# Attention stage: first layer norm a further round ahead, query/key projection at unit 6, and a new order of work on every engine

## The edit

The first layer norm (`stats1`, `mean1`, `inverse_deviation`, `norm1`, `add_output_bias`) runs for batch c+4 (lag N) in place of c+3, so there is one more round at the start. The transpose of the normed rows and the query/key projection stay at lag A; the projection moves from after `shifted_scores(7)` to after `scores(6)`. The transpose of `shift0` moves from behind unit 7 to the end of the round. The orders of all five engines and of `SIDE` are rewritten.

```diff
-    A, L, B, C, E, R = 3, 2, 1, 0, -1, -2
-    FIRST, LAST = -A, NB - R
+    N, A, L, B, C, E, R = 4, 3, 2, 1, 0, -1, -2
+    FIRST, LAST = -N, NB - R
     LOOP0 = 4
-    LOOPS = (NB - A - LOOP0) // NBUF
+    LOOPS = (NB - N - LOOP0) // NBUF
     def iterations(eng, body):
         for it in range(FIRST, LOOP0):
...
             eng.wait_ge(s, value)
-    SIDE = [("shift1", C), ("v", B), ("x2T", R), ("oT", E), ("logits", R),
-            ("onT", E), ("x1T", A), ("shift0", B), ("qk", A), ("proj", E)]
+    SIDE = [("v", B), ("shift1", C), ("x1T", A), ("x2T", R), ("oT", E),
+            ("qk", A), ("logits", R), ("onT", E), ("proj", E), ("shift0", B)]
     def side_use(j, c, name):
...
                                  [q_from:q_from + rows.stop - rows.start, :]).then_inc(stack_in[p], 16)
                 sp.dma_start(Qs[p][SHIFT_ROW:SHIFT_ROW + 1, :, :].rearrange("p h t -> p (h t)"),
                              w.zeros_bf[:, :]).then_inc(stack_in[p], 16)
-            if on(j, c, B):
-                send_shift(j, c, B, 0)
-            if on(j, c, R):
-                b, p, n = seq(j, c, R)
-                side_data(sp, j, c, "x2T")
-                sp.dma_start(xT[:, bass.ds(b * T, T)], xn2T[:, :]).then_inc(xT_out, 16)
             if on(j, c, R):
                 b, p, n = seq(j, c, R)
                 wait_alone(sp, score_done, b + 1)
                 sp.dma_start(env.table0[bass.ds(b * T, T), :].rearrange("(t p) d -> p t d", p=P),
                              xn2[:, :, :]).then_inc(table_out, 16)
+            if on(j, c, R):
+                b, p, n = seq(j, c, R)
+                side_data(sp, j, c, "x2T")
+                sp.dma_start(xT[:, bass.ds(b * T, T)], xn2T[:, :]).then_inc(xT_out, 16)
+            if on(j, c, B):
+                send_shift(j, c, B, 0)
             if on(j, c, A):
                 b, p, n = seq(j, c, A)
                 wait_alone(sp, split_step, 4 * b + 4)
...
             last.then_inc(filled, 1)
         def iteration(j, c):
+            project_values(j, c)
+            transpose_shift(j, c, C, 1)
+            weigh(j, c, E, 3)
             scores(j, c, 0)
             shifted_scores(j, c, 0)
             scores(j, c, 1)
-            transpose_shift(j, c, C, 1)
             shifted_scores(j, c, 1)
-            project_values(j, c)
             scores(j, c, 2)
+            transpose_norm1(j, c)
             shifted_scores(j, c, 2)
             scores(j, c, 3)
+            transpose_norm2(j, c)
             shifted_scores(j, c, 3)
-            weigh(j, c, E, 3)
+            transpose_outputs(j, c)
             scores(j, c, 4)
-            transpose_norm2(j, c)
             shifted_scores(j, c, 4)
             scores(j, c, 5)
-            transpose_outputs(j, c)
-            router(j, c)
             shifted_scores(j, c, 5)
             scores(j, c, 6)
-            weigh(j, c, C, 0)
-            transpose_weighed(j, c)
-            transpose_norm1(j, c)
+            project_queries_keys(j, c)
             shifted_scores(j, c, 6)
             scores(j, c, 7)
             shifted_scores(j, c, 7)
-            transpose_shift(j, c, B, 0)
-            project_queries_keys(j, c)
+            router(j, c)
+            weigh(j, c, C, 0)
             scores(j, c, 8)
             shifted_scores(j, c, 8)
-            project_outputs(j, c)
             scores(j, c, 9)
+            transpose_weighed(j, c)
             shifted_scores(j, c, 9)
             scores(j, c, 10)
+            shifted_scores(j, c, 10)
+            project_outputs(j, c)
             weigh(j, c, C, 1)
-            shifted_scores(j, c, 10)
             scores(j, c, 11)
             shifted_scores(j, c, 11)
+            transpose_shift(j, c, B, 0)
             weigh(j, c, C, 2)
         iterations(pe, iteration)
...
                                  bias=w.bk[:, 0:1]).then_inc(drained, 1)
         def iteration(j, c):
+            copy_shift(j, c, C, 1)
+            copy_outputs(j, c, E, 1)
             exponentials(j, c, 0)
             exponentials(j, c, 1)
+            copy_norm1(j, c)
             exponentials(j, c, 2)
-            copy_shift(j, c, C, 1)
-            copy_outputs(j, c, E, 1)
+            exponentials(j, c, 3)
             copy_norm2(j, c)
-            exponentials(j, c, 3)
             exponentials(j, c, 4)
             exponentials(j, c, 5)
-            copy_weighed(j, c)
-            copy_norm1(j, c)
             exponentials(j, c, 6)
-            copy_shift(j, c, B, 0)
             exponentials(j, c, 7)
-            score_decay(j, c)
             copy_queries_keys(j, c)
             exponentials(j, c, 8)
+            copy_weighed(j, c)
+            score_decay(j, c)
             exponentials(j, c, 9)
+            exponentials(j, c, 10)
             copy_outputs(j, c, C, 0)
-            exponentials(j, c, 10)
             exponentials(j, c, 11)
+            copy_shift(j, c, B, 0)
         iterations(act, iteration)
...
         def stats1(j, c):
-            if not on(j, c, A):
-                return
-            b, p, n = seq(j, c, A)
-            env.x_wait(dve, j, c + A)
+            if not on(j, c, N):
+                return
+            b, p, n = seq(j, c, N)
+            env.x_wait(dve, j, c + N)
         def mean1(j, c):
-            if not on(j, c, A):
-                return
-            b, p, n = seq(j, c, A)
+            if not on(j, c, N):
+                return
+            b, p, n = seq(j, c, N)
...
                                     ).then_inc(ln2_out, 1)
         def norm1(j, c, t):
-            if not on(j, c, A):
-                return
-            b, p, n = seq(j, c, A)
+            if not on(j, c, N):
+                return
+            b, p, n = seq(j, c, N)
             dve.wait_ge(ln1_rstd, b + 1)
-            if on(j, c, A - 1):
-                side_full(dve, j, c - 1, "x1T")
+            if on(j, c, A):
+                side_full(dve, j, c, "x1T")
             nc.vector.tensor_scalar(xn1[:, t, :], X[:, 2 * b + t, :], ln_mv[:, 0, t, 0:1],
                                     ln_rstd[:, 0, t:t + 1], ALU.subtract, ALU.mult
                                     ).then_inc(ln1_out, 1)
...
         def iteration(j, c):
             stats1(j, c)
+            add_value_bias(j, c)
+            norm2(j, c, 0)
+            norm2(j, c, 1)
+            reduce_scores(j, c, 0)
+            reduce_scores(j, c, 1)
             mean1(j, c)
-            reduce_scores(j, c, 0)
-            norm2(j, c, 0)
-            reduce_scores(j, c, 1)
-            add_value_bias(j, c)
-            norm2(j, c, 1)
             reduce_scores(j, c, 2)
             reduce_scores(j, c, 3)
+            invert_sums(j, c)
+            weighed(j, c)
+            reduce_scores(j, c, 4)
             norm1(j, c, 0)
-            invert_sums(j, c)
             norm1(j, c, 1)
-            weighed(j, c)
-            keep_logits(j, c)
-            reduce_scores(j, c, 4)
             reduce_scores(j, c, 5)
             reduce_scores(j, c, 6)
             reduce_scores(j, c, 7)
             reduce_scores(j, c, 8)
+            keep_logits(j, c)
+            reduce_scores(j, c, 9)
             one_and_decay(j, c)
+            reduce_scores(j, c, 10)
             add_residual(j, c)
+            score(j, c)
             stats2(j, c)
             mean2(j, c)
-            reduce_scores(j, c, 9)
-            score(j, c)
-            reduce_scores(j, c, 10)
             reduce_scores(j, c, 11)
         iterations(dve, iteration)
...
         def add_output_bias(j, c):
-            if not on(j, c, A):
-                return
-            b, p, n = seq(j, c, A)
+            if not on(j, c, N):
+                return
+            b, p, n = seq(j, c, N)
...
             ins.then_inc(split_step, 1)
         def iteration(j, c):
-            inverse_deviation(j, c, A, 0, ln1_stat, ln1_var, ln1_rstd)
+            inverse_deviation(j, c, N, 0, ln1_stat, ln1_var, ln1_rstd)
             cut(j, c, 0, 0)
             cut(j, c, 0, 1)
             cut(j, c, 1, 0)
             cut(j, c, 1, 1)
-            add_output_bias(j, c)
             cut(j, c, 2, 0)
             split(j, c, 0)
             cut(j, c, 2, 1)
             split(j, c, 1)
+            cut(j, c, 3, 0)
             split(j, c, 2)
-            cut(j, c, 3, 0)
+            cut(j, c, 3, 1)
             inverse_deviation(j, c, E, 1, ln2_stat, ln2_var, ln2_rstd)
-            cut(j, c, 3, 1)
             split(j, c, 3)
+            add_output_bias(j, c)
         iterations(pool, iteration)
     def attention_done(eng):
```

## The computation

```python
def _L0_attn_ref(x, W_qkv, b_qkv, W_o, b_o):          # x is _layernorm(x)
    qkv = x @ W_qkv.T + b_qkv
    qkv = qkv.reshape(b, t, 3, N_HEADS, D_HEAD)
    ...
    scores = jnp.einsum('bhqd,bhkd->bhqk', Q, K) / np.sqrt(D_HEAD)
    causal = jnp.triu(jnp.full((t, t), -jnp.inf, dtype=scores.dtype), k=1)
    attn = jax.nn.softmax(scores + causal, axis=-1)
    O = jnp.einsum('bhqk,bhkd->bhqd', attn, V)
    ...
    return O @ W_o.T + b_o
...
x = L0_attn_x
x = x + _L0_attn_ref(_layernorm(x, axis=-1), ...)
x = x + _L0_ffn_ref(_layernorm(x, axis=-1), ...)
```

## The kernel as it stood

| | |
|---|---|
| time, median of 3 runs (lowest to highest) | 1467.29 us (1466.66 to 1469.71) |
| profiled execution: time, span | 1463.59 us, 1461.8 us |
| first and last `scores` matmul start | 47.0 us, 543.2 us |
| busy over the whole span: PE, DVE, POOL, ACT | 80%, 65%, 50%, 41% |
| granted TensorE clock, mean | 0.9 |
| 100 to 500 us: DMA of the hardware queue | 50.28 MB, 53.5% of 16 engines |

### Its profile

How to read it: one execution, slowest core, us unless ns; L and a number is a source line. 1 busy time by engine, 2 the same in 40 slices (tenths; PEclk the granted TensorE clock), 3 DMA queues, 4 the chain that set the end, 5 groups by cost and what they waited for, 6 DMA issues and landing times. The chain is left out here.

```text
span 1461.8 us, 33326 instructions
## 1 busy us (share of the span) xinstructions
PE 1170.8 (80%) x9398; PEld 890.7 (61%) x9399; DVE 950.7 (65%) x2795; ACT 593.4 (41%) x1399; POOL 727.6 (50%) x947
## 2 busy tenths in 40 slices
PE   1588888888888886898999878878883279999871
PEld 0467667667676663575666556667773177888640
DVE  3577777767777764772666437888675695777533
ACT  1256656556566653111444222445532105555310
POOL 4566676766677641002556356545211006555476
PEclk9989999989999998999999879988997558999996
DMA  9545545555555534300233311111000003335325
GB/s 204 128 118 128 129 112 134 132 121 125 128 121 123 133 80 160 119 0 15 68 86 77 58 29 30 30 30 29 16 17 28 15 1 69 75 79 69 64 52 156
DMA packets 120672, 120.28 MB, mean 82 GB/s; under 512 B 21024, under 2 KB 108544, under 8 KB 115616
## 3 DMA queue, kind: packets, MB, share of 16 engines
q1 hardware_dynamic: 111072, 99.58, 26.9%
q0 software_dynamic: 9536, 19.90, 7.5%
HBM read 72.37 MB, written 40.76 MB: 77 GB/s over the span
## 5 line engine op out<-in xcount | busy, mean ns | idle before, releaser
L719 DVE TENSOR_REDUCE neg_max<-s 128x2 f32<-128x512 f32 (+1 forms) x384 | 248.3, 679 | 95.2 <-PE s L303 95.0
L510 ACT ACTIVATE probs<-st 128x512 f32<-128x512 f32 x384 | 219.6, 595 | 125.0 <-PE st L326 122.5
L778 POOL TENSOR_SCALAR_AFFINE_SELECT probs<-probs 128x512 f32<-128x512 f32 x256 | 161.8, 637 | 134.5 <-ACT probs L510 133.3
L303 PE MATMUL s<-Ks,Qs 128*128 128x128 bf16 (+1 forms) x1536 | 162.8, 232 | 81.3 <-DMA Qs<-zeros_bf 80.2
L1237 POOL DMA_INDIRECT e_xs<-table,e_at x170 | 161.1, 948 | 133.3 <-DVE e_h L1349 61.7
L303 PEld LDWEIGHTS s<-Ks,Qs 128*128 128x128 bf16 (+1 forms) x1536 | 120.1, 104 | 109.4 <-issue 52.5
L1295 PE MATMUL e_gb<-e_gu,e_xsT 128*128 x522 | 181.2, 458 | 0.1
L326 PE MATMUL st<-Qs,Ks 73*128 73x256 bf16 (+1 forms) x1024 | 158.7, 260 | 3.5 <-DMA Qs<-shiftT 2.7
L1332 ACT ACTIVATE e_gate<-e_gb,e_xs 128x128 f32<-128x128 f32 (+1 forms) x261 | 94.3, 397 | 113.6 <-PE e_gb L1295 113.5
L1343 DVE COPY e_hT<-e_hb 128x256 f32<-128x256 f32 x170 | 72.1, 424 | 82.7 <-PE e_hb L1304 82.3
L349 PE MATMUL o<-probs,V 128*32 128x256 f32 (+1 forms) x2048 | 113.5, 341 | 3.2 <-POOL probs L778 2.2
(11 more groups left out here) (212 smaller groups left out, 2367.3 us busy)
## 6 DMA issues: line engine op xcount, KB each, us to landing
Ks<-k_parts SPq DMA_DIRECT2D x96, 192.0 KB
Qs<-q_parts SPq DMA_DIRECT2D x96, 192.0 KB
e_sorted_y<-e_ys SPq DMA_DIRECT2D x41, 256.0 KB, 2.2
k_parts<-parts SPq DMA_DIRECT2D x32, 192.0 KB, 2.1
q_parts<-parts SPq DMA_DIRECT2D x32, 192.0 KB, 2.4
table<-xn SPq DMA_DIRECT2D x32, 132.0 KB, 2.7
table<-xn SPq DMA_DIRECT2D x8, 528.0 KB, 4.0
q_parts<-parts SPq DMA_DIRECT2D x32, 128.0 KB, 2.3
```

Of the source, the lines that this page charges most:

```text
L303: last = nc.tensor.matmul(dst[:, at:at + P], Qs[p][rows, h0 + h, t * P:(t + 1) * P], Ks[p][rows, h0 + h, k * P:(k + 1) * P], start=(at == ...
L510: nc.scalar.activation(probs[g][:, part * 512:(part + 1) * 512], st_bank[i % ST_BANKS][:, :], ACT.Exp, scale=scale).then_inc(exp_done, 1)
L719: nc.vector.tensor_reduce(by_tile[:, t, h1:h1 + nh], s_bank[i % S_BANKS][:, 0:nh * (t + 1) * P].rearrange("p (h k) -> p h k", h=nh), AX.X, ...
L778: nc.gpsimd.affine_select(out=tile, in_=tile, compare_op=ALU.is_ge, fill=0.0, base=0, pattern=[[0, GH], [1, P]], channel_multiplier=-1).th ...
```

## Timing with the edit

Run time went down by 3.1%.

The changed kernel takes 1422.05 us (median of 4 runs, 1416.96 to 1424.28) against 1466.97 us for the kernel before: 0.9693 of it, 95% interval 0.9655 to 0.9730, or 45 us less. The profiled execution has a span of 1421.5 us against 1461.8. ScalarE's last copy of row maxima (`shiftT`) starts at 506.2 us against 546.4, so all 40 us of the difference of the spans lie in the attention stage; the stages behind it are unchanged.

A forecast was written before the change was run, and what follows sets the result against it. The prediction took TensorE's wait for the stacks, 2.0 us a round, to bound the kernel. 13.6 busy + 1.4 idle = 15.0 us, 0.6 less a round; over some 30 rounds 1467 - 18 = 1449 us, range 1418 to 1474.

The forecast's parts named there:

- the stacks bound the kernel: Attention stage: queries and keys set the pace; TensorE's idle 2.0 us of each 15.6 us round is the wait for them.
- TensorE's busy time at 13.6 us a round: Attention stage: TensorE is busy 87.2 of 100 us, so 13.6 us a round, carried unchanged into the new round.
- the estimate of 3 to 4 us of slack: Between projection and scores: the new orders give 3 to 4 us of slack, more than the 2.0 us lost.
- an earlier projection and a later first score: TensorE's order: projection earlier, so GpSimd's split begins 1 to 2 us sooner; first scores later, behind values, shift1's transpose, last weighing.
- the extra round at the start: Start of the attention stage: running the norm a round ahead costs nothing, since its added round is nearly empty.
- the new wait for shift0: TensorE, next round: shift0, sent at the round's end, comes late; about 1.4 us of each round returns as idle time.
- Its path: shift0's way to its use: last exponential, copy and transfer, 4.1 us in all.
- The transfer: shift0's DMA transfer: 3.0 us to landing, the median.
- The steps ahead of it: Before shift0's DMA transfer: 1.1 us, by estimate, added to the 3.0 us median landing.
- The work that covers the path: TensorE before shift0 is wanted: two weighings of 0.86 us, values, transpose and one unit (0.9), so 2.6 us.
- The forecast's side case: Attention rounds: if shift0's DMA transfer is hidden, a gain near 50 us is open.
- The rival: shift0 queues behind stack loads, up to 7.8 us to landing; TensorE waits 2.6 us a round; 1485 us; slower 0.22.

## Review

### Why the prediction was right in direction and too small

The main cause of the measured gain: TensorE's wait at the start of the rounds for the queries' and keys' stacks fell from 50.7 to 5.9 us between 100 and 500 us of the trace. The change starts the stacks' trip through DRAM earlier against the scores: from the first scores of a round to the store of its pieces are 15.3 us on the mean of eight rounds, against 17.8. That this wait was what the old order lost is shown by the kernel before with lighter stack loads and all its orders kept: 1393.8 us, 72 us under the kernel before.

- That the stacks bound the kernel, at 2.0 us a round, was right and even too low. The same kernel with light loads ran a round in 13.4 us against 15.6, so they cost 2.2. Beside the idle time the wait cost clock: a granted clock of 0.93 before, 1.00 in the steady rounds after and with light loads. The forecast left the clock out and kept TensorE's busy time at 13.6 us a round. The old order with light loads needs 13.0 at the clock of 1.00, and the new order needs 13.5: that the term came out right is luck, as two changes that the forecast did not name nearly cancel in it.
- That the change takes this wait off was right, and the estimate of 3 to 4 us of slack was somewhat high: the pieces are stored 2.4 us sooner after the first scores. That it does so through an earlier projection and a later first score is shown in part. With the projection put back late and nothing else, the changed kernel took 1447.8 us against 1422.1, but TensorE then waited for VectorE's row maxima and not for the stacks. The two parts in the old order each lost time. The new head of the round alone (transpose of shift1, values and last weighing ahead of the first scores) took the wait for the stacks away, but put a wait for GpSimd's last mask cut in its place, at a clock of 0.86 against 0.92 (1483.1 us, the kernel before 1465.2). The early projection with the norm a round ahead halved the wait for the stacks without storing the pieces sooner, and lost that time to a shared bank (1476.6 us). Of the orders that were run, only those with both parts gain.
- That the extra round at the start costs nothing held: the first scores start at 46.9 us against 47.0.
- The step that failed is the size of the new wait for shift0, the transposed row maxima, priced at 1.4 us a round (its own terms, 4.1 - 2.6, give 1.5). It exists, in 22 waits of 11.7 us together over some 28 rounds, so 0.4 us a round. Its path was priced at 4.1 us and took 3.6: the transpose starts at 303.12 and the shifted scores at 306.76. Two misses partly cancel in it. The transfer was priced at 3.0 us and took 1.7. The steps ahead of it were priced at 1.1 us and took 1.9, as the copy ends at 304.06 and SyncE sends it at 305.04, behind two stores of its own. The work that covers the path was priced at 2.6 us and takes 3.6 - 0.5 (the wait in that round) = 3.1.
- The 3.0 us was the median of two kinds of transfer. Two of the kernel before, shift1 sent at 315.45 ahead of the stack loads, and shift0 sent at 319.86 behind them:

```profile
DMA to landing us min/median/max: 1.7/1.7/1.7
```

```profile
DMA to landing us min/median/max: 6.9/6.9/6.9
```

  Between 250 and 360 us of that kernel every shift1 landed in 1.7 to 1.8 us and every shift0 in 3.8 to 6.9; with light stack loads shift0 took 2.9 to 3.6. In the changed kernel shift0 is sent before the next round's loads are issued, and both kinds land in 1.7 to 1.9 us.
- The sum follows from the wait. Forecast: 13.6 busy + 1.4 = 15.0 us a round, 18 us in all. Measured: 0.943 x 14.3 = 13.5 busy + 0.8 idle = 14.3 us, 40 us on the spans and 45 on the medians. Of the 0.8, shift0 is 0.4, and the remaining wait for the stacks and a wait for the router's maximum, which the forecast did not have, are 0.2 each. The forecast's side case, the transfer hidden and a gain near 50 us, came closest.
- The rival, shift0 stuck behind the stack loads for up to 7.8 us, did not come about: its longest landing is 4.7 us and its longest wait 1.2 us.

Not all of what the stacks cost came back. With light loads in both, the new order is 21 us slower than the old one (1415.0 against 1393.8 us). The trace of that kernel shows two small waits in each round that the old order lacks, for shift0 (7.0 us in 14 rounds) and for the router's maxima (3.9 us), and a VectorE that is busy 95.4 of 100 us. A round of it is 0.9 us longer (14.3 against 13.4): TensorE idles 0.8 us against 0.4 and is busy 13.5 us against 13.0, with some 172 matmul records in either. Why the same work takes longer was not traced. With shift0 alone sent earlier the changed kernel took 1414.5 us, and TensorE then waited for VectorE's row maxima instead. VectorE itself has a new wait in the changed kernel, 20.8 us between 100 and 500 us, for the store of the second norm's rows. How the 21 us divide between shift0 and VectorE was not settled.

### What to carry to other kernels

When a loop through DRAM spans two rounds of a pipeline, count it from the use to the production of the data, not by the engines' busy shares: here the full new order stored the pieces 2.4 us sooner and took off most of a wait, although no engine was busy for more than 87 of 100 us. Look next at what else waits on the same engines: each part of the change alone only swapped one wait for another (1483 and 1477 us). And price a small transfer by the moment at which it will be sent, not by the median over all of its kind: behind the stack loads it took 3.8 to 6.9 us, clear of them 1.7.

### What the hardware showed that I had not expected

**A wait on TensorE costs more than its length.** After 3.56 us of idle before 326.64, the kernel before ran its first units at the full 0.39 us, and from about 327.4 us until about 331 ran two pairs of score and shifted score units in 0.63 us each:

```profile
326.64 0.39 PE L303 MATMUL s<-Ks,Qs 128*128 128x128 bf16 x4 [3.56 <-DMA Qs<-zeros_bf]
...
328.67 0.63 PE L303 MATMUL s<-Ks,Qs 72*128 72x128 bf16 x4
...
331.46 0.40 PE L303 MATMUL s<-Ks,Qs 72*128 72x128 bf16 x4
```

The engine ran at its higher level (2.4 GHz) for 0.8 us behind the wait and then at the lower one (1.2 GHz) for some 4 us. Behind a wait as long two rounds earlier it ran at the lower level at once, and until about 300 us:

```profile
294.00 0.60 PE L303 MATMUL s<-Ks,Qs 128*128 128x128 bf16 x4 [3.53 <-DMA Qs<-zeros_bf]
...
300.32 0.39 PE L373 MATMUL side<-ident,xn 128*128 128x128 f32 x2
```

The Trainium skill, "TensorE: Matmul & The Clock Gate", section "HAM oscillation — how this bites in real kernels", describes waits for DMA between tiles that let TensorE's clock fall; this trace agrees that the clock falls around such waits.

**A small tensor-scalar on VectorE can last until a GpSimd instruction beside it ends.** The same instruction in the kernel before and in the changed kernel, then GpSimd in the changed kernel:

```profile
306.39 0.16 DVE L676 TENSOR_SCALAR decay<-decay 128x2 f32<-128x2 f32 x1
```

```profile
301.52 0.83 DVE L676 TENSOR_SCALAR decay<-decay 128x2 f32<-128x2 f32 x1
```

```profile
301.17 1.16 POOL L804 TENSOR_TENSOR qk_rest<-qk,parts 128x512 f32<-128x512 f32 x1
```

An addition on 2 elements a partition takes 0.83 us and ends at 302.35, when GpSimd's subtraction ends (302.33); in the kernel before it took 0.16 us. VectorE's reciprocal on as many elements is not held: it takes 0.15 us at 303.20, while GpSimd runs from 303.17 to 303.79. The addition's mean between 300 and 400 us is 832 ns, and the norm's tensor-scalar went from a mean of 387 to 718 ns (100 to 500 us). The new orders set them beside long GpSimd instructions. Between 300 and 400 us these tensor-scalars, the addition and those of both norms, are busy 24.4 us where they were busy 10.6. That is 14 of the 20 points by which VectorE's busy share rose, from 73.3 to 93.7%: the share counts blocked time. Most of the rest comes with the shorter rounds. The Trainium skill, "SBUF — State Buffer", section "Who interferes with whom", calls the port pair that VectorE and GpSimd share an exclusive lock, taken by tensor-scalar in its 2-port modes; the rows above agree, as VectorE's instruction started second and ended with GpSimd's. No run here moved these instructions alone, so what they cost the kernel is argued, not shown.
